# Layer 1's matrix in own pieces, loads spread over the gathers, seven PSUM banks, four early gathers under way

### Which function is being tuned?

```python
e = jnp.stack([tbl_f[ids[:, f]] for f in range(40)], axis=1)      # [2048, 40, 32]
iidx, jidx = jnp.triu_indices(40, k=1)
z = jnp.einsum('bpd,pde,bpe->bp', e[:, iidx], bilinear, e[:, jidx])  # 780 pairs
h = jnp.concatenate([z, dense_ctx], axis=1)                       # 796
h = jnp.maximum(h @ W_top1 + b_top1, 0.0)                         # 512
h = jnp.maximum(h @ W_top2 + b_top2, 0.0)                         # 256
y = h @ W_top3                                                    # 1
```

### Which lines change?

Each piece of `w1` has its own semaphore, and each "h1" waits for its own piece. The pair matrices come in pieces of at most four quads with own semaphores; the loads from quad 4 on, and those of `w1`, are each held back until two more gathers have landed. `w2` comes in four loads. Layer 1's two banks join the ring, which has seven; its accumulation takes two of them from the first "h1" on. The first twelve gathers may be four deep, the later ones two or one as before. The orders of the engines are new; all seven "h1" now stand behind the last "tr".

```diff
-TRING = 5
+BANKS = 7
-LANES = 2
+LANES = 4
+DEEP = 12
+PIECE = 4
+PIECES = [(q, a, min(q + 1, a + PIECE)) for q in range(NQ) for a in range(0, q + 1, PIECE)]
...
-    PE = ("cast*2 look*8 step*1 cast*1 step*2 look*8 sum*1 step*2 cast*1 step*2 look*8 sum*6 step*4 look*8",
-          "step*2 look*2 sum*2 step*5 sum*4 step*3 tr*1 sum*4 step*5 sum*5 step*4 tr*1 sum*4 step*2 tr*1 step*7",
-          "sum*3 step*4 sum*8 step*4 h1*1 step*4 sum*12 step*4 h1*1 tr*1 step*4 sum*4 step*5 sum*4 step*4 sum*6",
-          "step*3 sum*4 step*4 tr*1 sum*4 step*5 sum*3 step*4 h1*1 tr*2 h1*1 step*4 sum*7 step*5 sum*8 step*9",
-          "sum*5 step*5 sum*3 step*4 sum*8 step*4 sum*10 h1*3")
-    DVE = ("hot*12 mult*2 hot*5 mult*1 hot*4 mult*3 hot*2 mult*1 hot*7 mult*1 hot*2 mult*1 hot*2 mult*106",)
+    PE = ("cast*2 look*10 step*1 cast*1 step*2 look*6 sum*1 look*2 sum*1 step*4 cast*1 look*6 sum*3 step*4",
+          "look*5 step*3 sum*5 look*5 tr*2 step*4 sum*3 step*4 sum*3 step*4 sum*4 tr*1 step*4 sum*5 step*6",
+          "sum*4 step*6 sum*8 step*7 sum*4 tr*1 step*4 sum*4 step*6 sum*8 step*8 sum*4 step*4 sum*6 tr*1 step*4",
+          "sum*8 step*7 sum*5 tr*1 step*4 sum*4 step*4 sum*4 step*4 sum*4 tr*1 step*7 sum*4 step*6 sum*13",
+          "step*4 h1*1 step*4 sum*10 h1*6")
+    DVE = ("hot*14 mult*3 hot*8 mult*1 hot*1 mult*1 hot*1 mult*2 hot*5 mult*1 hot*1 mult*2 hot*4 mult*105",)
...
+        seen = set()
+        self.w_need = []
+        for s in steps:
+            need = {(s.q, b // PIECE * PIECE, min(s.q + 1, b // PIECE * PIECE + PIECE)) for b in s.bs}
+            self.w_need.append(sorted(need - seen))
+            seen |= need
...
-        users = []
+        free = [(None, b) for b in range(BANKS)]
...
+            if what == ("h1", 0):
+                n = 2
             if n:
-                self.slot[what] = len(users) % TRING
-                self.before[what] = [users[x - TRING] for x in range(len(users), len(users) + n) if x >= TRING]
-                users += [what] * n
+                self.slot[what] = [b for _, b in free[:n]]
+                self.before[what] = [user for user, _ in free[:n] if user]
+                free = free[n:]
+                if what[0] != "h1":
+                    free += [(what, b) for b in self.slot[what]]
...
+        self.end_banks = [b for _, b in free[:3]]
+        self.h1_banks = self.slot["h1", 0]
...
-        t_ps = psum("t_ps", [P, TRING, BANK])
+        t_ps = psum("t_ps", [P, BANKS, BANK])
         z_ps = psum("z_ps", [P, BANK])
-        h1_ps = psum("h1_ps", [P, 2, BANK])
-
-        w_in = [sem(f"w_in{q}") for q in range(NQ)]
+
+        w_in = {piece: sem(f"w_in{piece[0]}_{piece[1]}") for piece in PIECES}
...
-        w1_in = sem("w1_in")
+        w1_in = [sem(f"w1_in{c}") for c in range(plan.chunks)]
...
-            load_w(LQ)
-            for q in range(LQ + 1, NQ):
-
-                wait_row(sp, (q - LQ - 1) * QUAD * TILES + 2)
-                load_w(q)
-                if q == LQ + 2:
+            gate = 2
+            for q in range(LQ, NQ):
+                for piece in PIECES:
+                    if piece[0] == q:
+                        wait_row(sp, gate)
+                        load_w(piece)
+                        gate += 2
+                if q == LQ:
...
-                c = q - LQ - 2
-                if 0 <= c < plan.chunks:
-                    sp.dma_start(w1[:, c, :], args["w1"][c * P:(c + 1) * P, :]).then_inc(w1_in, 16)
+                elif q < NQ - 1:
+                    wait_row(sp, gate)
+                    load_w1(q - LQ - 1)
+                    gate += 2
             for c in range(NQ - LQ - 2, plan.chunks):
-                sp.dma_start(w1[:, c, :], args["w1"][c * P:(c + 1) * P, :]).then_inc(w1_in, 16)
-            sp.dma_start(w2[:, :, :], args["W_top2"].rearrange("(k p) n -> p k n", p=P)).then_inc(consts_in, 16)
+                wait_row(sp, min(gate, TILES * NFG - 1))
+                load_w1(c)
+                gate += 2
+            for k in range(M1):
+                load_w2(k)
...
-                ahead = 1 if k % 4 == 0 else LANES
+                ahead = LANES if k < DEEP else 1 if k % 4 == 0 else 2
                 for old in range(max(k - LANES, 0), k - ahead + 1):
                     wait_row(pool, old)
...
                     if c == 0:
                         pe.wait_ge(dense_in, 32)
-                        pe.wait_ge(w1_in, 16 * plan.chunks)
+                        wait_banks(("h1", 0))
                         layer1(dense_t[:, :], w1_dense, True, False)
+                    pe.wait_ge(w1_in[c], 16)
                     pe.wait_ge(z_saved, c // 2 + 1)
                     layer1(zt[:, c, :], w1[:, c, :], False, c == plan.chunks - 1)
```

More of the change, by code:

```diff
@@ L297, in wait_stack @@
             engine.wait_ge(stacked, number["stack", q, part])
+        end = plan.end_banks
         block = ctx.enter_context(nc.Block())
@@ L303, in _, with load_w, load_w1, load_w2 @@
         def _(sp):
-            def load_w(q):
-                a, n = q * (q + 1) // 2 * P, (q + 1) * P
-                sp.dma_start(w[:, a:a + n], args["w_quads"][:, a:a + n]).then_inc(w_in[q], 16)
+            def load_w(piece):
+                q, lo, hi = piece
+                a, b = (q * (q + 1) // 2 + lo) * P, (q * (q + 1) // 2 + hi) * P
+                sp.dma_start(w[:, a:b], args["w_quads"][:, a:b]).then_inc(w_in[piece], 16)
+            def load_w1(c):
+                sp.dma_start(w1[:, c, :], args["w1"][c * P:(c + 1) * P, :]).then_inc(w1_in[c], 16)
+            def load_w2(k):
+                sp.dma_start(w2[:, k, :], args["W_top2"][k * P:(k + 1) * P, :]).then_inc(consts_in, 16)
             sp.dma_start(ids_t[:, :], args["ids_t"]).then_inc(ids_t_in, 16)
@@ L359, in _ @@
                     for x in range(2):
-                        bank = (plan.slot["cast", q] + x) % TRING
-                        i = act.copy(ids_all[0:LROWS, q, x * BANK:(x + 1) * BANK], t_ps[0:LROWS, bank, :])
+                        i = act.copy(ids_all[0:LROWS, q, x * BANK:(x + 1) * BANK],
+                                     t_ps[0:LROWS, plan.slot["cast", q][x], :])
                     i.then_inc(ids_spread, 1)
@@ L367, in _ @@
                         act.wait_ge(look_made, NLOOK[q, EACH[q] - 1] + 1)
-                        act.copy(x_t[:, q, :], t_ps[:, plan.slot["look", q, 0], 0:B]).then_inc(stacked, 1)
+                        act.copy(x_t[:, q, :], t_ps[:, plan.slot["look", q, 0][0], 0:B]).then_inc(stacked, 1)
                     else:
@@ L371, in _ @@
                         lo, hi = (part * 2 * E, (part + 1) * 2 * E) if q in HALVES else (0, P)
-                        act.copy(x_t[lo:hi, q, :], t_ps[lo:hi, plan.slot["tr", q, part], 0:B]).then_inc(stacked, 1)
+                        act.copy(x_t[lo:hi, q, :], t_ps[lo:hi, plan.slot["tr", q, part][0], 0:B]).then_inc(stacked, 1)
                 else:
@@ L383, in _ @@
             for m in range(M1 // 2):
-                act.activation(h1t[:, m, :], h1_ps[:, 0, m * B:(m + 1) * B], ACT.Relu,
+                act.activation(h1t[:, m, :], t_ps[:, plan.h1_banks[0], m * B:(m + 1) * B], ACT.Relu,
                                bias=b1[:, m:m + 1]).then_inc(h1_act, 1)
             act.wait_ge(h2_made, 1)
-            act.activation(h2t[:, 0, :], t_ps[:, 0, 0:B], ACT.Relu, bias=b2[:, 0:1]).then_inc(h2_act, 1)
+            act.activation(h2t[:, 0, :], t_ps[:, end[0], 0:B], ACT.Relu, bias=b2[:, 0:1]).then_inc(h2_act, 1)
             act.wait_ge(y_made, 1)
-            act.copy(y_row[:, :], t_ps[0:1, 2, 0:B]).then_inc(y_saved, 1)
+            act.copy(y_row[:, :], t_ps[0:1, end[2], 0:B]).then_inc(y_saved, 1)
             act.wait_ge(y_saved, 1)
@@ L419, in _ @@
                         dve.wait_ge(summed, k - PRING + 1)
-                    dve.tensor_tensor(prod[:, k % PRING, 0:s.n * B], t_ps[:, plan.slot["step", k], 0:s.n * B],
+                    dve.tensor_tensor(prod[:, k % PRING, 0:s.n * B], t_ps[:, plan.slot["step", k][0], 0:s.n * B],
                                       x_t[:, s.bs[0]:s.bs[0] + s.n, :].rearrange("p q b -> p (q b)"),
@@ L426, in _ @@
             for m in range(M1 // 2, M1):
-                dve.tensor_scalar(h1t[:, m, :], h1_ps[:, 1, (m - M1 // 2) * B:(m - M1 // 2 + 1) * B],
+                dve.tensor_scalar(h1t[:, m, :], t_ps[:, plan.h1_banks[1], (m - M1 // 2) * B:(m - M1 // 2 + 1) * B],
                                   b1[:, m:m + 1], 0.0, ALU.add, ALU.max).then_inc(h1_dve, 1)
             dve.wait_ge(h2_made, 2)
-            dve.tensor_scalar(h2t[:, 1, :], t_ps[:, 1, 0:B], b2[:, 1:2], 0.0, ALU.add, ALU.max).then_inc(h2_dve, 1)
+            dve.tensor_scalar(h2t[:, 1, :], t_ps[:, end[1], 0:B], b2[:, 1:2], 0.0, ALU.add, ALU.max).then_inc(h2_dve, 1)
         @block.tensor
@@ L453, in layer1 @@
                 for m in range(M1):
-                    i = pe.matmul(h1_ps[:, m // 2, m % 2 * B:(m % 2 + 1) * B], weights[:, m * P:(m + 1) * P], rows,
```

(22 more changed lines are left out.)

### What did one profiled run look like?

One profiled execution on the slowest core, in us unless ns is written; L12 is line 12 of the kernel. 1 busy time (PEld: TensorE's weight loads), 2 busy tenths in 40 slices (PEclk: granted clock), 3 DMA queues, 4 the chain that ended last, 5 costly groups with the idle time before them and its releaser, 6 DMA issues.

```text
span 165.8 us, 2771 instructions; the slowest of 8 cores (158.2 to 165.8 us)
## 1 busy us (share of the span) xinstructions
PE 132.5 (80%) x1070; PEld 77.0 (46%) x1070; DVE 90.9 (55%) x153; ACT 13.5 (8%) x28; POOL 47.8 (29%) x52
## 2 busy tenths in 40 slices
PE   0599899989995999910000999969999999999994
PEld 0474556426452446600000664644466747545881
DVE  0039769997675678750000005655998389887021
ACT  3022020200000010100000000000020100001022
POOL 0414226554444547174531444620000000000000
PEclk9999999999999699975555559996999999999999
DMA  3557532016102500520169100000000000000000
GB/s 34 126 164 195 184 132 89 12 19 186 16 4 25 184 12 11 149 73 6 9 177 329 51 11 9 10 8 4 0 2 4 0 0 0 4 0 4 0 0 0
DMA packets 6294, 9.30 MB, mean 56 GB/s; under 512 B 2149, under 2 KB 3974, under 8 KB 6282
## 3 DMA queue, kind: packets, MB, share of 16 engines
q1 hardware_dynamic: 4312, 8.24, 16.1%
q0 software_dynamic: 1536, 0.79, 3.9%
q10 hardware_dynamic: 434, 0.11, 0.5%
HBM read 9.13 MB, written 0.00 MB: 55 GB/s over the span
## 4 chain that ended last, share of the span: by engine, by line
PE 43%; DMA 39%; issue 7%; POOL 7%; SPq 1%; ACT 1%; DVE 0%; POOLq 0%
DMA emb<-in_tbl,idx 33%; PE t_ps L507 16%; PE z_ps L522 12%; PE h_ps L454 11%; POOL emb L343 7%; DMA w<-in_w 4%; DMA idx<-in_ids 2%; PE t_ps L546 2%; PE t_ps L552 1%; PE t_ps L496 1%; SPq L329 1%; DVE prod L420 0%; ACT h2t L387 0%; SPq L327 0%; SPq L310 0%
## 5 line engine op out<-in xcount | busy, mean ns | idle before, releaser
L420 DVE TENSOR_TENSOR prod<-t_ps,x_t 128x512 f32<-128x512 f32 (+1 forms) x115 | 66.9, 637 | 52.5 <-issue 41.2
L343 POOL DMA_INDIRECT emb<-in_tbl,idx x48 | 47.6, 992 | 60.8 <-DMA emb<-in_tbl,idx 49.0
L507 PE MATMUL t_ps<-x_t,w 32*128 32x256 f32 x420 | 49.0, 419 | 4.6 <-issue 2.6
L507 PEld LDWEIGHTS t_ps<-x_t,w 32*128 32x128 f32 x420 | 34.2, 197 | 26.4 <-issue 25.0
L522 PE MATMUL z_ps<-prod,pick 128*32 128x512 f32 (+1 forms) x248 | 34.3, 559 | 0.1
L409 DVE TENSOR_SCALAR hot<-ids_all,ramp 125x1024 f32<-125x1024 f32 x34 | 23.3, 746 | 8.5 <-ACT ids_all L361 8.3
L454 PE MATMUL h_ps<-dense_t,w_dense 16*128 16x256 f32 x8 | 3.7, 645 | 20.2 <-DMA w<-in_w 20.2
L482 PE MATMUL t_ps<-hot,look 125*32 125x256 f32 x272 | 19.6, 421 | 0.2
L469 PE MATMUL t_ps<-row_no,ident 16*125 16x256 f32 x32 | 10.9, 505 | 6.1 <-DMA pick<-in_pick 6.1
L454 PE MATMUL h_ps<-zt,w 128*128 128x256 f32 x56 | 15.1, 424 | 0.0
L522 PEld LDWEIGHTS z_ps<-prod,pick 128*32 128x32 f32 x248 | 8.1, 110 | 14.4 <-issue 9.3
(11 more groups left out here) (14 smaller groups left out, 9.7 us busy)
## 6 DMA issues: line engine op xcount, KB each, us to landing
w<-in_w SPq DMA_DIRECT2D x7, 256.0 KB
look<-in_tbl_look SPq DMA_DIRECT2D x3, 500.0 KB
emb<-in_tbl,idx POOLq DMA_INDIRECT x48
w<-in_w_quads SPq DMA_DIRECT2D x1, 640.0 KB, 5.8
look<-in_tbl_look SPq DMA_DIRECT2D x1, 625.0 KB
w<-in_w_quads SPq DMA_DIRECT2D x1, 576.0 KB
w<-in_w_quads SPq DMA_DIRECT2D x1, 512.0 KB
w<-in_W_top SPq DMA_DIRECT2D x1, 512.0 KB
```

Of the source, the lines that this page charges most:

```text
L343: pool.indirect_dma_start(out=emb[t][:, f * E:(f + 1) * E], out_offset=None, in_=tables[f], in_offset=bass.IndirectOffsetOnAxis(ap=idx[t][ ...
L420: dve.tensor_tensor(prod[:, k % PRING, 0:s.n * B], t_ps[:, plan.slot["step", k], 0:s.n * B], x_t[:, s.bs[0]:s.bs[0] + s.n, :].rearrange("p ...
L507: i = pe.matmul(t_ps[:, plan.slot["step", k], x * B:(x + 1) * B], w[a:a + E, col:col + P], x_t[a:a + E, s.q, :], start=True, stop=True)
```

### How long did it take before?

| | |
|---|---|
| Median of three runs | 168.31 us (166.19 to 169.15) |
| The profiled execution's own time | 167.61 us |
| Its span on the slowest core (cores: 158.2 to 165.8) | 165.8 us |
| TensorE (PE) busy | 132.5 us, 80% |
| VectorE (DVE) busy | 90.9 us, 55% |
| GpSimd (POOL) idle until a gather had landed | 49.0 us |
| PE busy in 40 slices | 0599899989995999910000999969999999999994 |
| TensorE's granted clock, tenths | 9999999999999699975555559996999999999999 |
| PE busy from 70 to 90 us, granted clock | 1.10 us, 0.56 |
| PE busy from 90 to 95 us, granted clock | 3.67 us, 0.50 |
| Data moved from 70 to 90 us | 110 GB/s |

### What did the forecast say?

TensorE was taken to bound the kernel, but for one 20.2 us wait: span 165.8 - 20.2 - 3.6 = 142.0 us, plus 1.8 us outside the span, 143.8 us, and one for stalls; forecast 145 us, range 139 to 153.

### Did it help?

New time over old: 0.8565, so faster.

The changed kernel takes 143.26 us (median of four runs, 142.32 to 144.50), the kernel before, measured beside it, 167.78 us (166.19 to 169.15). The ratio is 0.8565, with a 95% interval of 0.8399 to 0.8732: faster by 13 to 16%. In some executions the cores of one die, or of both, are granted a lower clock and end some per cent later, which is why ranges stand beside the medians.

What follows compares the result with a forecast made beforehand.

Steps and rivals of the forecast that it cites:

- One long wait of TensorE: At the first layer-1 product, mid-order: TensorE waits 20.2 us for all seven matrix pieces; the change removes it.
- Either remedy: The layer-1 wait leaves the path twice: each chunk waits for its own piece, and all seven stand after the last transpose.
- The sum: Whole span: 165.8 - 20.2 - 3.6 = 142.0 us; with 1.8 us of the run's time above its span, 143.8 us.
- 3.6 us of slow clock: Dense part and chunk 0 after the wait: without the idle stretch the clock stays up, giving back 7.46 - 2 x 1.93.
- The next limit: The gathers: last landing must come to about 105 us, expected 100 to 105, with about 36.8 us of work behind.
- some stalls are likely: TensorE's waits as the last gathers land: some microseconds likely, one added to the forecast.
- Four gathers at the start and the spread loads: GpSimd's gathers: these two must bring the last landing to about 105 us; 100 to 105 expected.
- the seven banks: TensorE's waits for VectorE's products: the banks take at most 1.8 us, left as slack outside the sum.
- Slower, if loads beside every gather hold the later ones at 3 us each: 36 later gathers from about 24 us: last lands at 132 us, time about 171 us; slower had chance 0.02.

### Why was the prediction right, and which step of it was not?

The forecast was 145 us (139 to 153), the measurement 143.3 us. Its claims in turn:

**One long wait of TensorE, 20.2 us for all seven pieces of layer 1's matrix, bounds the kernel, and the change removes it.** Right, and this is the main cause: with own semaphores alone in the kernel before, the time falls from 168.7 to 153.9 us, 14.8 of the 24.5 us that the whole change brings. Either remedy is enough, as the forecast said: with the joint wait put back into the changed kernel, where layer 1 stands last, it took 145.1 us (142.9 to 148.1) and the layer-1 product waited for nothing.

**The sum: the span is 165.8 us less the wait of 20.2 us and 3.6 us of slow clock behind it, 142.0 us.** The number came out (142.6 us), its step did not; that is luck. The sum takes what is left once the wait is gone for TensorE's own work. That work is far shorter: with all 48 gathers allowed four under way, TensorE waits for none on one of the chip's two dies in the profiled execution (the other die is slowed by something that was not found). That die's cores end at 131 to 135 us there, at a clock that fell to 0.81, and at 121 to 123 us in the other five executions, at 1.00. And the end is set by something else: with own semaphores alone the gain was 14.8 us and not 23.8, because TensorE then waited 11.8 us at two transposes, 5.75 us of it for the last gather, issued at 110.1 us. In the changed kernel it waits 11.5 us at transposes, all for gathers. Nor did the clock stay up without the long idle stretch. On the slowest core of the changed kernel it is 0.62 from 102 to 106 us, 0.50 from 106 to 110 us and 0.60 from 110 to 114 us, behind a wait of 1.5 us that ended at 102.5 us; 0.50 is 1.2 GHz. The work behind the last transpose takes 40.1 us there, and 35.1 us on a core of the same execution whose clock is 1.00. In all TensorE was busy for 19.2 us at about 0.50 on the slowest core; half of it is 9.6 us, and 142.6 - 11.5 - 9.6 = 121.5 us, an estimate, meets the 121 to 123 us. The Trainium skill says in TensorE: Matmul & The Clock Gate, part 1, that the throttled state is the default and activity releases it. The clock's fall at the waits that ended at 53.1, 70.6 and 102.5 us and its rise under the work behind them agree; two waits of 1.3 and 1.5 us that ended at 85.8 and 94.2 us left it at 1.00.

**The next limit is the gathers; their last landing must come to about 105 us; some stalls are likely, and one microsecond is added for them.** The limit was named rightly, its weight was not. On the slowest cores, and in the last row on a core of the die that was not slowed, in us:

| Kernel | last gather issued | span | behind it |
|---|---|---|---|
| before | 107.9 | 165.8 | 57.9 |
| before, four-deep start | 104.5 | 159.0 | 54.5 |
| before, own semaphores | 110.1 | 152.2 | 42.1 |
| before, own semaphores and four-deep start | 109.1 | 151.1 | 42.0 |
| after, two-deep start | 109.7 | 150.7 | 41.0 |
| after, bulk loads | 106.0 | 145.9 | 39.9 |
| after, joint wait | 101.1 | 142.2 | 41.1 |
| after | 99.9 | 142.6 | 42.7 |
| after, all gathers four deep, core 0 | 68.9 | 131.2 | 62.3 |

Where the joint wait still bounds, more than 54 us follow the last gather. Where it doesn't, 40 to 43 us follow it in six kernels, whatever else differs. That the gathers set the end there is shown by the start alone: with the first twelve gathers two deep again, the changed kernel's last gather came 9.7 us later and its time rose by 10 us, to 153.4 us. Only where the gathers were done by 69 us did TensorE's own work bound, at 131 us in the profiled execution, where the clock was about 0.8 from 80 us on, and at 121 to 123 us in the others. The changed kernel waits 11.5 us at transposes and not one; the forecast held because the last gather came 8 us earlier than before, which left the span where the sum had put it.

**Four gathers at the start and the spread loads bring the last landing to 100 to 105 us.** Right: the transpose that needs the last gather starts at 102.5 us. But the two are needed together. Without the deep start the changed kernel takes 153.4 us. Without the spread loads part of the lead is given back: with bulk loads the 36 later gathers take 77.4 us, with spread loads 70.5 us, and the changed kernel with bulk loads takes 147.4 us. As to why, the Trainium skill's DMA: Bandwidth & Descriptors, under "Issuing engines are not separate DMA queues", says that transfers issued by ScalarE, the sync engine or GpSimd end up on the same 16 DMA engines and interleave. The trace agrees: where the pair matrix and layer 1's pieces were issued in one go, the DMA engines were 0.81 busy from 83 to 90 us and the next two gathers started 6.5 us apart. The new orders and the seven banks, the latter of which the forecast left as slack, gave about 4 us: own semaphores and the four-deep start, with everything else as before, took 151.6 us, the changed kernel with bulk loads 147.4 us.

**Slower, if loads beside every gather hold the later ones at 3 us each.** It did not happen: 70.5 us for 36 gathers is 2.0 us each, as in the kernel before (69.0 us).

What stays open: how the 4 us of orders and banks divide, and why the clock fell behind one wait of 1.5 us and not behind another.

### What carries over to other kernels?

The price of a wait is what the next limit leaves of it: before a hole of 20 us is booked as a gain, follow the other stream (here the gathers) to its own end and add what must stand behind it. A stream of transfers that is let run ahead at the start keeps its lead only if later loads leave it room: of a lead of 9.5 to 10.2 us at gather 12 the last gather kept 8.0 us with spread loads and 1.9 us with bulk loads, so the two changes belong together. A forecast that comes out is not yet a right sum: here 20 us of waits and slow clock stood where TensorE's own work had been put. A wait placed early in an in-order engine's program can be cured by finer semaphores or by a later place, and one of the two is enough.

### What did the runs show of the hardware that was not expected?

With all 48 gathers four deep, GpSimd issued them almost without a pause until 69 us on all eight cores. In the profiled execution the four cores of die 0 ended at 131 to 135 us, those of die 1 at 163 to 176 us; in the other five those of die 0 at 121 to 123 us, those of die 1 at 164 to 180 us. All six took 177.6 to 181.7 us. On core 7 TensorE was granted 0.50 of its clock from 40 to 70 us and was busy for 4.5 of the 20 us from 40 to 60; a record of 0.58 us started each 2.9 us, without a named releaser, until just after the last gathers, and from 80 us on it worked without a gap. VectorE idled too, 13.7 us at one time without a named releaser. What holds one die's engines back while gathers run four deep was not found.

TensorE's clock also fell without a hole. On die 0 of that profiled execution TensorE worked without a gap from 45 to 100 us, yet its granted clock went from 1.00 to 0.81, on two cores at 54 us and on the other two at 71 us, and stayed at 0.81 up to 100 us; in the other five executions the mean over the span was 1.00 on these cores. What lowered it was not found.
